# Masks of two units made by one VectorE operation in the first chunk of a graph-attention kernel

**Profile.** The page is one execution under the profiler, slowest core; times in us unless marked ns, Lnnn a source line. Parts: engine busy times, 40 slices in busy tenths (PEclk is TensorE's granted clock), DMA queues, the critical chain, the costliest instruction groups (busy, mean ns, idle before and its releaser), DMA issues.

```text
span 233.9 us, 4608 instructions; the slowest of 8 cores (230.2 to 233.9 us)
## 1 busy us (share of the span) xinstructions
PE 197.9 (85%) x1623; PEld 129.6 (55%) x1623; DVE 195.4 (84%) x463; ACT 153.8 (66%) x314; POOL 127.1 (54%) x166
## 2 busy tenths in 40 slices
PE   8698539899986299899999979999999699999900
PEld 7013439766435256566655646665656358888800
DVE  2003799999999999999999899999999776999560
ACT  2012889875777599799999689898999227800020
POOL 1015856997232089878778556676675636900000
PEclk9999967999996569999999999999999979999975
DMA  3998999999399927736754533843400002000100
GB/s 65 288 345 135 151 157 170 166 138 157 57 177 142 170 43 136 137 50 104 128 95 79 91 50 58 137 71 55 88 0 1 0 3 90 1 0 5 65 7 28
DMA packets 6798, 22.46 MB, mean 96 GB/s; under 512 B 1008, under 2 KB 1520, under 8 KB 6768
## 3 DMA queue, kind: packets, MB, share of 16 engines
q0 software_dynamic: 4608, 16.78, 44.4%
q1 hardware_dynamic: 2160, 5.31, 7.2%
HBM read 38.34 MB, written 0.52 MB: 166 GB/s over the span
## 4 chain that ended last, share of the span: by engine, by line
PE 38%; DVE 33%; DMA 9%; issue 7%; POOL 4%; ACT 3%; SPq 2%; DVEq 0%; ACTq 0%
PE acc_ps L1239 34%; DVE q_sb L800 18%; DVE mask L700 7%; DMA q_sb<-in_xT 5%; DMA mask<-in_adjT 5%; POOL q_sb L514 3%; DVE q_sb L811 2%; PE stat_ps L1192 2%; PE stat_ps L1184 2%; ACT branch L604 1%; POOL mask L467 1%; SPq L431 1%; ACT above L643 1%; DVE tau_sb L836 1%; DVE tau_sb L839 1%
## 5 line engine op out<-in xcount | busy, mean ns | idle before, releaser
L1239 PE MATMUL acc_ps<-q_sb,hD 128*128 128x384 f32 (+1 forms) x384 | 123.6, 469 | 3.5 <-DVE q_sb L811 2.0
L604 ACT ACTIVATE branch<-q_sb,b_steep 128x384 bf16<-128x384 f32 (+1 forms) x178 | 95.3, 568 | 22.5 <-DVE q_sb L800 22.1
L514 POOL TENSOR_TENSOR q_sb<-q_sb,above 128x384 f32<-128x384 f32 (+1 forms) x86 | 77.0, 909 | 39.2 <-ACT above L643 38.1
L800 DVE SCALAR_TENSOR_TENSOR q_sb<-rho_ps,b_col,mask 128x384 f32<-128x384 f32 (+1 forms) x188 | 97.0, 558 | 0.2
L1239 PEld LDWEIGHTS acc_ps<-q_sb,hD 128*128 128x128 f32 x384 | 70.3, 193 | 37.8 <-POOL q_sb L514 10.2
L643 ACT ACTIVATE above<-tau_row,E_steep 128x384 bf16<-128x384 f32 (+1 forms) x86 | 49.0, 582 | 1.0 <-POOL q_sb L514 0.2
L1184 PEld LDWEIGHTS stat_ps<-mask_parts,mask 128*128 128x128 bf16 x512 | 29.0, 98 | 35.8 <-ACT branch L604 21.9
L1184 PE MATMUL stat_ps<-mask_parts,mask 128*128 128x7 bf16 (+1 forms) x512 | 31.9, 168 | 16.2 <-ACT branch L604 15.8
L467 POOL DMA_DIRECT2D mask<-in_adjT x32 | 21.2, 672 | 31.0 <-DMA q_sb<-in_xT 15.1
L811 DVE SCALAR_TENSOR_TENSOR q_sb<-tau_ps,E_even,q_sb 128x256 f32<-128x256 f32 (+1 forms) x74 | 35.3, 517 | 1.3 <-ACT tau_row L612 1.3
L700 DVE TENSOR_SCALAR mask<-mask 128x1536 bf16<-128x1536 bf16 (+2 forms) x32 | 29.1, 908 | 1.5 <-DMA mask<-in_adjT 1.5
(11 more groups left out here) (125 smaller groups left out, 111.2 us busy)
## 6 DMA issues: line engine op xcount, KB each, us to landing
mask<-in_adjT POOLq DMA_DIRECT2D x16, 384.0 KB, 8.5
mask<-in_adjT POOLq DMA_DIRECT2D x8, 768.0 KB, 8.1
q_sb<-in_xT SPq DMA_DIRECT2D x8, 512.0 KB, 10.4
mask<-in_adjT POOLq DMA_DIRECT2D x8, 512.0 KB, 5.3
q_sb<-in_x_own SPq DMA_DIRECT2D x1, 512.0 KB, 3.2
out_dram<-q_sb SPq DMA_DIRECT2D x2, 192.0 KB, 2.4
out_dram<-q_sb SPq DMA_DIRECT2D x1, 128.0 KB, 2.5
W_sb<-in_W SPq DMA_DIRECT2D x1, 64.0 KB, 1.9
```

The lines of the kernel that those rows point to most:

```text
L514: nc.gpsimd.tensor_tensor(place, place, above[:, m % NB, 0:WIDTHS[c]], ALU.mult)\
L604: nc.scalar.activation(branch[:, n % NV, 0:WIDTHS[c]], weights_of(c, j)[0], ACT.Sigmoid, bias=b_steep[:, j:j + 1], scale=STEEP).then_inc(b ...
L800: nc.vector.scalar_tensor_tensor(out=place, in0=rho_ps[c % 2][:, 0:WIDTHS[c]], scalar=b_col[:, j:j + 1], in1=mask_of(c, j), op0=ALU.max, o ...
L1239: nc.tensor.matmul(acc_ps[c % 2][:, 0:WIDTHS[c]], hD[:, j, :], weights_of(c, j)[0], start=(j == 0), stop=(j == NT - 1)).then_inc(mm_done, 1)
```

**Starting point.**

- median of 3 runs: 235.04 us (234.85 to 236.98)
- the profiled execution's own time: 235.68 us
- its span, slowest core (core 1): 233.9 us
- busy in the span: PE / DVE / ACT / POOL: 197.9 / 195.4 / 153.8 / 127.1 us
- DVE busy, 28 to 81 us: 52.42 of 53.00 us
- PE / DVE busy, 81 to 131 us: 48.35 / 49.83 of 50.00 us
- DMA share, 28 to 81 us / 81 to 131 us: 0.94 / 0.57
- chain that ended last, by engine: PE 38%, DVE 33%, DMA 9%, issue 7%

**Task.**

```python
h = x @ W                                            # 8192 x 128
e = leaky_relu((h @ a_src)[:, None] + (h @ a_dst)[None, :], negative_slope=0.2)
valid = (adj > 0) & (h.sum(axis=1) != 0)[None, :]    # adj: 8192 x 8192 int32
att = where(valid, softmax(where(valid, e, -1e9), axis=1), 0.0)
L = valid.sum(axis=1); top = att.max(axis=1)
attention = where(att >= 1e-4, att, 0.0) * L[:, None]
attention = where((top > 1e-4)[:, None], attention, 0.0)
x = layernorm(x + elu(h + attention @ h))            # output 8192 x 128
```

**Modification.** The mask of unit 0 and that of unit 1 are made as before. From then on, in chunk 0, the call that made the mask of one unit makes two units' masks in one operation over two neighbouring slots, at every second unit: units (2, 3), (4, 5), ... (14, 15). The pair is made where the first of its two masks was made, waits for both loads, and raises `mask_done` by 2. The masks of chunks 1 and 2 stay as they were.

```diff
+            def mask_pair(n):
+
+                dve.wait_ge(adj_loaded[slot(n)], lands(n))
+                dve.wait_ge(adj_loaded[slot(n + 1)], lands(n + 1))
+                at = slot(n) * SLOT
+                pair = mask[:, :, :].rearrange("p m s -> p (m s)")[:, at:at + 2 * SLOT]
+                nc.vector.tensor_scalar(pair, pair, 0.0, None, ALU.is_gt).then_inc(mask_done, 2)
+
             def masks_ahead(c, j):
 
                 n = unit_of(c, j)
                 if c == 0 and j == 0:
                     masks(0)
                 if j % UT[c] == UT[c] - MASK_LEAD and n + 1 < NU:
-                    masks(n + 1)
+                    if 0 < n < UNIT0[1] - 1:
+                        if n % 2:
+                            mask_pair(n + 1)
+                    else:
+                        masks(n + 1)
```

**Effect.** The kernel now needs 0.86% more time.

The kernel takes 237.53 us (median of 20 runs, 235.65 to 240.73) against 235.51 us before (20 runs, 234.10 to 240.39). The ratio is 1.0086, 95% interval 1.0064 to 1.0107: slower by 0.9%, where a gain of 1.6 us was forecast. The profiled execution took 237.84 us, its slowest core (core 7) 236.0 us.

What follows compares the result with a forecast made beforehand. VectorE was taken to set the pace from 28 to 81 us: masks gain 3.6 us, a wait costs about 1.2 us, net 2.4 us, two thirds kept, 1.6 us. Forecast 233.4 us, range 231.7 to 235.5 us.

Steps and rivals of the forecast that it cites:

- The masks become cheaper, 12.8 us to 9.2 us, a gain of 3.6 us: Chunk 0, units 2 to 15 on VectorE: 14 masks of 12.8 us become 7 pairs of 9.2 us, gaining 3.6 us.
- The first pair waits about 1.2 us for unit 3: At 30.84 us on VectorE the first pair also needs unit 3, landing at 32.1 us: new wait about 1.2 us.
- The wait is a plain term of VectorE's sum: Start of chunk 0: the 1.2 us wait is set against the 3.6 us gain, leaving VectorE about 2.4 us earlier.
- VectorE sets the pace alone: Between 28 and 81 us VectorE, busy 52.42 of 53 us, sets the pace, so its mask costs lie on the path.
- The later pairs find their data: Pairs after the first do not wait: unit 5 lands at about 37 us, unit 7 at about 42 us, before due.
- Two thirds of what is won in chunk 0 is kept: After chunk 0 TensorE, ScalarE and GpSimd share the path; of about 2.4 us gained, 1.6 us is kept.
- The named way to the slower side: Pairs save only 1 us, a starting wait of 1.5 us or more delays TensorE's first statistics: about 236 us.

**Why the prediction was wrong.**

**The main cause.** The first pair holds back the start of TensorE. It needs the adjacency of unit 3 (a unit is four tiles), which landed about 1.7 us after VectorE came for it. The two operations that make `branch_parts`, without which TensorE can form no row statistics, stood behind the pair on VectorE. In the mean of the cores TensorE began 6.58 us after unit 1's mask instead of 4.67 us. The slots for later loads come free only by these row statistics, so the loads came late: VectorE, thanks to the cheaper masks, was 0.8 us ahead of the kernel before at unit 12, and then lost 2.5 us up to unit 16, mostly in waits for loads. With all pairs kept and `branch_parts` made ahead of the first, the kernel took 235.59 us against 236.09 us before (ratio 0.9984, 0.9945 to 1.0022), instead of the 1.0086 (1.0064 to 1.0107) of the change, although VectorE still waited for unit 3 on most cores.

The first pair by itself, with all other masks single, made the kernel slower by 0.8% (ratio 1.0082, 1.0056 to 1.0108). That this is as much as the full change doesn't show the same path: there VectorE, with no savings from later pairs, stayed about 2 us behind by its own wait and longer operations, and only one core waited for a load at the end of the chunk. The pair delays both engines; which delay counts depends on what the later pairs win back.

Point by point:

- *The masks become cheaper, 12.8 us to 9.2 us, a gain of 3.6 us.* Right in kind, too large in size. In the mean of the cores the lengths fell from 11.94 to 9.03 us, by 2.9 us. The step also took lengths for time: as neighbouring records overlap by about 0.08 us, VectorE won 2.4 us (10.85 to 8.48 us from each mask's start to the next operation's). That a pair pays GpSimd's disturbance once instead of twice is consistent with this. The Trainium skill, GPSIMD Engine Reference, section 1 (Specifications), says that GpSimd shares its SBUF interfaces with VectorE, with contention for VectorE instructions in a 2-port mode or with two inputs in SBUF. This case's traces agree that masks beside GpSimd's work are longer: 1.95 us against 0.54 us for one width; they don't show in which mode the masks ran.
- *The first pair waits about 1.2 us for unit 3.* Right in kind, somewhat small: 1.71 us on the slowest core, 1.65 us in the mean.
- *The wait is a plain term of VectorE's sum.* This step failed, and it is the one that turned the sign. I counted the wait and not what was queued behind it. On the slowest core TensorE had been idle for 7.50 us, against 4.41 us on the same core before, and began late, in both kernels at the low level of its clock (granted 0.50, that is 1.2 GHz). It stayed there until 42 us; before, it had left that level by 38 us (granted 0.81 from 34 to 38 us, 1.00 from 38 to 42 us). A group of eight matmuls for `h` took 1.91 us in the low stretch and 1.0 to 1.1 us later on. The Trainium skill, TensorE: Matmul & The Clock Gate, Part 1, says that the clock is throttled by default and released by activity; the rows agree in that the low stretch moved with the start.
- *VectorE sets the pace alone.* This step failed too. It was busy 52.42 of 53 us, but TensorE's row statistics free the slots for the loads, and the DMA share was 0.94 over the same stretch. After the change VectorE was busy 47.96 of 53 us on the slowest core and chunk 0 still ended later, while TensorE's busy time from 50 to 70 us rose from 18.8 to 19.9 of 20 us in the mean of the cores. That VectorE, TensorE and the loads were nearly even, so that relieving one shows the next, fits these figures; it is argued from them and not tested by itself.
- *The later pairs find their data.* This step failed. It held up to unit 11, but 2.4 us of waits came before units 12 to 16. The load of unit 16 hangs on the row statistics of units 8 and 9, so TensorE's delay returned here. Even with TensorE nearly on time (pairs from unit 4 only, 5.01 against 4.67 us), where the masks' lengths fell by 3.4 us, 1.8 us came back as waits for loads, and the ratio was 0.9984 (0.9945 to 1.0023).
- *Two thirds of what is won in chunk 0 is kept.* The sign was wrong and so was the share: chunk 0 took 1.70 us longer (46.93 against 45.23 us in the mean of the cores), and VectorE's last operation started 1.88 us later (226.69 against 224.81 us). In these executions what chunk 0 lost was carried to the end whole.
- *The named way to the slower side* was a long first wait that delays TensorE's first statistics. That part came true. Its other half, pairs that save only 1 us, did not: they save 2.4 to 2.9 us, and it was slower nevertheless.

Left open: how much the transfers and how much TensorE hold back the 3 us that later pairs save, and, for the first pair alone, how much of the loss would go if `branch_parts` were made ahead of it. With 13 of TensorE's products left out, the wait before unit 16 fell from 1.29 to 0.56 us in the mean of the cores; on one core its load was issued 1.7 us earlier and masked only 0.24 us earlier. But the clock of TensorE fell as well, and too few executions could be compared.

**What to carry to other kernels.**

When operations are merged, the merged one waits for the last of its inputs; list what stands behind it on the same queue and which engine is idle for that, above all near the start. Make the small operation that another engine is waiting for before the one that may wait. An engine at 99% is no proof that it is the only bound: before counting a saving, look at what frees its next input, here the row statistics and a DMA share of 0.94.

**What the runs showed of the hardware that was not expected.**

- With less work TensorE ran at a lower clock: with 13 products of chunk 0 left out, its busy time from 50 to 70 us fell from 19.01 to 11.47 us on core 0 and its granted clock from 1.00 to 0.66. No time was seen to be won (237.4 and 237.5 us against 236.1 us), but that is two executions against one.
- An earlier issue bought little on one core, where the DMA share from 50 to 70 us was 0.94 instead of 0.82: issued 1.7 us earlier, a load of 768 KB landed 9.3 us after its issue instead of 7.8 us.
- With the change TensorE started 1.9 us late, near 31 us; chunk 0 ended 1.7 us later and the kernel's last VectorE operation came 1.9 us later, although VectorE had been 0.8 us ahead in between.
- Records of neighbouring VectorE operations overlap by about 0.08 us, so seven operations fewer saved 2.4 us where their lengths say 2.9 us.
